# A test-time-training layer with a gated feed-forward on one core: VectorE's second gate half moved behind the second pick, and each rectified half waits for its own gate half

## The chip, the cores and the metric

One Trainium2 chip, of which the program uses one core. The metric is device time in microseconds of one execution. The time before is the median of three runs.

## The reference, cut to what matters

For `x` of shape (2, 4096, 512): `xn = layernorm(x)`. A recurrent layer with a state `W` of 512 x 64 (learning rate 0.01) runs over the 4096 positions of each batch: from `h = layernorm(xn)*gamma + beta` it makes keys, queries (64 wide) and values (512 wide), and

```python
def step(W, qkv):
    q_t, k_t, v_t = qkv
    y_t = jnp.einsum('bds,bs->bd', W, q_t)
    pred = jnp.einsum('bds,bs->bd', W, k_t)
    err = pred - v_t
    W = W - TTT_LR * err[:, :, None] * k_t[:, None, :]
    return (W, y_t)
...
xr = mu_r * x + (1.0 - mu_r) * x_prev
xk = mu_k * x + (1.0 - mu_k) * x_prev
r = jax.nn.sigmoid(jnp.einsum('btc,dc->btd', xr, W_r))
k = jnp.einsum('btc,dc->btd', xk, W_k)
k_act = jnp.square(jax.nn.relu(k))
out = r * jnp.einsum('btc,dc->btd', k_act, W_v)
```

The result is `x + (xn + y) * silu(out)`, where the lower part takes `xn` as its `x`. All is float32.

## The kernel before, in words

The 8192 rows are 32 tiles of 256 rows, taken in turn from the two batches, so that two recurrences run side by side. A tile is two chunks of 128 rows (j = 0, 1). Within a chunk the recurrence is solved at once: a triangular 128 x 128 system is built from the keys and its inverse is made by doubling. That inverse takes six levels. At each level i VectorE "picks" (`pick_factors`, L1025, instruction L1029: it reads the sum in `x_ps` and masks it into `ypick`), TensorE multiplies (`couple_blocks`, into `a_ps`), ScalarE copies that out (`turned_blocks`, tile `turn`), VectorE transposes the other factor (`flip`, L1018), and TensorE adds the product into `x_ps` (`double_blocks`, L1436). Then comes the next pick.

Float32 products are made from pairs: each operand is split into a rounded high part (by ScalarE) and the remainder, the low part (by VectorE, helper at L840, or by GpSimd), and three products are summed (`split_mm`, L1261). So every operand has a "high" and a "low" instruction; `gate_low(t, m)` is the low part of one half (m = 0 or 1, two of four channel chunks) of the gate rows `xrT`. It reads `act32` (named `act` in the profile).

The tile `act32` is used twice. First it holds the mixed gate rows, read by `gate_low`. Then `relu(t, m)` on ScalarE (L664) writes the rectified key rows of the feed-forward into half m of it, so the rectified half must wait until the gate low part has read that half. The wait is on the semaphore `xr_lo`, which each `gate_low` raises by one.

Everything is ordered by hand: each engine has a `step(t)` that issues its work for tile t, with the tail of tile p = t-1 and the head of tile n = t+1 between it. The first and the last tile have orders of their own. Thirty tiles (t = 1 to 30) use the common `step`; those from 3 on run in a loop of two tiles a turn. Each engine takes its instructions strictly in its order; a wait holds all that is behind it.

The part that the change touches, for tile t, on each engine:

- TensorE: `couple_blocks(t, 1)`, four transposes of the next tile (`xn_transposes(n, 0)`, L1295), state and output of the previous tile (`s_and_y(p, 0)`), `double_blocks(t, 1)`, twelve products of the feed-forward keys (`k_half(t, 1, 0)`), `couple_blocks(t, 2)`, `xn_transposes(n, 1)`, twelve more (`k_half(t, 1, 1)`), `double_blocks(t, 2)`, `s_and_y(p, 1)`, `couple_blocks(t, 3)`, then the gate products `r_half`.
- What these wait for: `couple_blocks(t, i)` for pick i; `double_blocks(t, i)` for the turned copy and the flip; `xn_transposes(n, 1)` for `relu(t, 0)`; `s_and_y(p, 1)` for the state's low part (`s_low(p, 0)`) and for `y_added(p, 0)`, which empties `y_ps`; `s_and_y(p, 0)` for `qg_low(p)`; `r_half(t, 0, 0)` for both gate low parts.
- VectorE: `qg_low(p)`, `masked_rest(t)` (L1023), then the stretch that the change reorders, then pick 3, `xn_rebuilt(p, 1)` (L1076), the statistics of a later tile (L884, L891), pick 4.
- ScalarE: `transposed(n, 0)`, `s_high(p, 0)`, `relu(t, 0)`, `turned_blocks(t, 2)`, `squared(t, 0)`, `transposed(n, 1)`, `relu(t, 1)`, `turned_blocks(t, 3)`.
- GpSimd: `at_low(t)` (L433), then `output(p, 0)`, which waits for `y_added(p, 0)` and multiplies and adds (L448, L450), then `act_low(t, 0)` and `act_low(t, 1)` (L442), `xn_low(n)` (L415), `output(p, 1)`.

Of the kernel before, what the change touches and what calls it, by code (L numbers as in the profile page):

```python
# [58 lines left out]
def build(nc, x, Wkq_t, bkq, Wv_t, bv, columns, Wr_t, Wfk_t, Wfv_t, out):  # L59
# [23 lines left out]
    with ctx:  # L83
# [6 lines left out]
        def sem(name):  # L90
            return ctx.enter_context(nc.semaphore(name))
# [137 lines left out]
        xr_lo = sem("xr_lo")  # L229
# [79 lines left out]
        def bank(t, what):  # L309

            return f_ps[(t.par + (what in SECOND)) % 2]
# [10 lines left out]
        def states(p, j):  # L322

            closing = isinstance(p.pair, int) and p.off == NT - 1
            return p.nth(J, j) - closing
# [202 lines left out]
        def _(act):  # L528
# [130 lines left out]
            def relu(t, m):  # L659
                act.wait_ge(k_mm, t.nth(2, m + 1))  # L660
                if not (isinstance(t.pair, int) and t.off < 1):
                    act.wait_ge(act_lo, t.nth(2, 0))
                act.wait_ge(xr_lo, t.nth(2, 2))
                nc.scalar.activation(act32[:, 2 * m:2 * m + 2], bank(t, f"k{m}").rearrange("p (c q) -> p c q", c=2), ACT.Relu).then_inc(relu_ev, 1)  # L664

            def squared(t, m):
# [131 lines left out]
            t = Tile(0, NT - 1)  # L798
            p = t + -1
# [32 lines left out]
        def _(dve):  # L832
# [5 lines left out]
            def rest(out_, in_, hi):  # L838

                return V.tensor_tensor(out_, in_, hi.bitcast(F32), ALU.subtract)  # L840
# [62 lines left out]
            def carry_over(n):  # L903

                before = n + -1
                dve.wait_ge(xt_ev, before.nth(J, 2))
                V.tensor_copy(carry[before.par], xt[:, :, TT:TT + 1]).then_inc(carried, 1)
# [21 lines left out]
            def low(n, m, own, dst, hi, lo):  # L929

                part = slice(m * HC, (m + 1) * HC)
                dve.wait_ge(hi, n.nth(2, m + 1))
                rest(dst[1][:, part], own[:, part], dst[0][:, part]).then_inc(lo, 1)
# [11 lines left out]
            def gate_mix(n, m):  # L945
                mixed(n, m, 0, xr_part, act32, xr_mix)

            def gate_low(n, m):
                low(n, m, act32, xrT, xr_hi, xr_lo)

            def kq_rows(t):

                dve.wait_ge(kq_back, t.nth(1, 1))
                dve.wait_ge(kept, t.nth(1, 1))
                if not (isinstance(t.pair, int) and t.off < 1):
                    dve.wait_ge(at_lo, t.nth(1, 0))
                f = bank(t, "kq")
                for j in range(J):
                    last = V.scalar_tensor_tensor(kq32[:, j], f[:, TT + j * C:TT + (j + 1) * C], st_keep[t.par][:, 2, j:j + 1],
                                                  bias_kq, ALU.mult, ALU.add)  # L960
                last.then_inc(kq_ev, 1)
                dve.wait_ge(kq_ev, t.nth(1, 1))
                rows = blocks(t.par)
                for j in range(J):
                    k32 = kq32[:, j, 0:DS].unsqueeze(1).to_broadcast([P, 2, DS])
                    last = rounded(rows[:, j, K_HI2], k32)
                rounded(rows[:, :, K_HI], kq32[:, :, 0:DS]).then_inc(kn_hi, 1)
                rounded(qn[:, :, 0:DS], kq32[:, :, DS:KQ]).then_inc(qn_hi, 1)
                dve.wait_ge(kn_hi, t.nth(1, 1))
                for j in range(J):  # L970
                    k32 = kq32[:, j, 0:DS].unsqueeze(1).to_broadcast([P, 2, DS])
                    last = rest(rows[:, j, K_LO2], k32, rows[:, j, K_HI2])
                last.then_inc(kn_lo, 1)
                dve.wait_ge(qn_hi, t.nth(1, 1))
                rest(qn[:, :, DS:KQ], kq32[:, :, DS:KQ], qn[:, :, 0:DS]).then_inc(qn_lo, 1)
# [39 lines left out]
            def flip(t, i):  # L1015

                dve.wait_ge(picked, t.nth(LEVELS, i))
                V.transpose(lastT, ypick[:, 1]).then_inc(flipped, 1)  # L1018
# [7 lines left out]
            def pick_factors(t, i):  # L1026

                dve.wait_ge(x_up, t.nth(LEVELS, i - 1))
                V.tensor_tensor(ypick, x_ps[:, 0:C].unsqueeze(1).to_broadcast([P, 2, C]), pick[:, i - 1],  # L1029
                                ALU.mult).then_inc(picked, 1)  # L1030
                if i <= FLIPS:
                    flip(t, i)

            def inverse_done(p):

                dve.wait_ge(x_up, p.nth(LEVELS, LEVELS))
                V.tensor_tensor(ypick, x_ps[:, 0:C].unsqueeze(1).to_broadcast([P, 2, C]), pick[:, LEVELS],
                                ALU.mult).then_inc(t_done, 1)

            def t_low(p):  # L1040
                dve.wait_ge(t_hi, p.nth(1, 1))
                for j, whole in ((1, ypick[:, 1]), (0, b_ps[:, 0:C])):
                    last = V.scalar_tensor_tensor(inv[1][:, j], whole, -LR, inv[0][:, j].bitcast(F32),
                                                  ALU.mult, ALU.subtract)
                last.then_inc(t_lo, 1)
# [14 lines left out]
            def s_low(p, j):  # L1060
                dve.wait_ge(sc_hi, states(p, j + 1))
                rest(s_lo[p.par], s_ps[p.par], s_hi[p.par]).then_inc(sc_lo, 1)
# [16 lines left out]
            def y_added(p, j):  # L1079
                dve.wait_ge(y_mm, p.nth(J, j + 1))  # L1080
                dve.wait_ge(xn_again, p.nth(J, j + 1))
                V.tensor_tensor(o[:, j], y_ps, o[:, j], ALU.add).then_inc(y_add, 1)  # L1082
# [9 lines left out]
            def step(t, main=True, prev=True, nxt=True, begun=False, ahead=True):  # L1092

                p, n = t + -1, t + 1
                if prev:
                    inverse_done(p)
                if main and not begun:
                    kq_rows(t)
                if prev:
                    t_low(p)  # L1100
                if main and not begun:
                    v_rows(t, 0)
                if nxt:
                    carry_over(n)
                if prev:
                    xn_rebuilt(p, 0)
                if nxt and not begun:
                    normalise(n)
                if prev:
                    bg_low(p)  # L1110
                if main and not begun:
                    masked(t)
                    v_rows(t, 1)
                if begun:
                    masked_rest(t)
                    stats(n)
                    gate_mix(t, 0)
                    gate_mix(t, 1)
                    pick_factors(t, 2)
                if prev:  # L1120
                    qg_low(p)
                if main and not begun:
                    masked_rest(t)
                if main:
                    gate_low(t, 0)
                    gate_low(t, 1)
                if begun:
                    normalise(n)
                if nxt:
                    first_column(n)  # L1130
                if main and not begun:
                    pick_factors(t, 2)
                if prev:
                    s_low(p, 0)
                    y_added(p, 0)
                if main:
                    pick_factors(t, 3)
                if begun:
                    weight_low(4, (1,))
                if prev:  # L1140
                    xn_rebuilt(p, 1)
                if ahead and not begun:
                    stats(t + 2)
                if main:
                    pick_factors(t, 4)
                if prev:
                    y_added(p, 1)
                if nxt:
                    key_mix(n, 0)
                if main:  # L1150
                    pick_factors(t, 5)
                if prev:
                    s_low(p, 1)
                if nxt:
                    key_mix(n, 1, (CC - 2,))
                if main:
                    pick_factors(t, 6)
                if nxt:
                    key_mix(n, 1, (CC - 1,))
                    key_low(n, 0)  # L1160
                if main:
                    gated_mix(t, 0)
                if nxt:
                    key_low(n, 1)
                    gate_mix(n, 0)
                if main:
                    gated_mix(t, 1)
                if nxt:
                    gate_mix(n, 1)
                if begun:  # L1170
                    stats(t + 2)
# [51 lines left out]
            t = Tile(0, NT - 1)  # L1223
            p = t + -1
# [492 lines left out]
```

## Time and profile before

| what | value |
|---|---|
| median of three runs | 1169.44 us (1168.8 to 1169.82) |
| the profiled execution's own time | 1168.62 us |
| its span in the profile | 1166.8 us |
| mean granted TensorE clock | 0.996 of full speed |
| TensorE busy | 1145.1 us, 98% of the span |
| VectorE busy | 980.1 us, 84% |
| ScalarE busy | 662.4 us, 57% |
| GpSimd busy | 574.8 us, 49% |

The busy share of TensorE counts matmuls whose ends are modelled and overlap, so a gap of a few tenths of a microsecond hardly shows in it. The starts of its matmuls show such a gap; the chain of waits shows what they waited for.

### The profile page before, as it was taken

What the parts mean: (1) busy time and instruction counts of PE and PEld (TensorE: products, weight loads), DVE (VectorE), ACT (ScalarE), POOL (GpSimd) and SP (SyncE); (2) the same over time, 40 slices, a digit from 0 to 9 for tenths busy, and PEclk for the clock granted to TensorE, in tenths of its full rate; (3) what the DMA queues carried; (4) which work ended last, traced back from release to release, by engine and by line L of the source; (5) the groups of instructions that cost most, each with busy time, mean ns of one, the idle gap of its engine ahead of it and who ended that gap; (6) DMA issues with size and microseconds to landing.
All of it is one profiled execution on the core that took longest, in us unless ns stands there. A gap on an engine that the chain in (4) does not pass through costs nothing.

```text
span 1166.8 us, 21404 instructions
## 1 busy us (share of the span) xinstructions
PE 1145.1 (98%) x6777; PEld 1000.5 (86%) x6777; DVE 980.1 (84%) x2117; ACT 662.4 (57%) x1466; POOL 574.8 (49%) x629
## 2 busy tenths in 40 slices
PE   7799999999999999999999999999999999999998
PEld 6688888888888888888888888888888888888886
DVE  8788888888888888888888888888888888888885
ACT  7555556555566555555555665555655555555553
POOL 2644455545555444555454555445564445554534
PEclk9899999999999999999999999999999999999999
DMA  5111110111101111101111101111011111011000
GB/s 201 37 46 55 46 53 22 45 54 45 54 20 52 45 54 45 54 18 54 45 54 45 45 27 45 54 45 54 18 54 45 54 45 54 18 54 45 32 31 37
DMA packets 29797, 55.39 MB, mean 47 GB/s; under 512 B 2384, under 2 KB 3024, under 8 KB 29776
## 3 DMA queue, kind: packets, MB, share of 16 engines
q1 hardware_dynamic: 28800, 54.53, 12.9%
q10 hardware_dynamic: 976, 0.60, 0.2%
q8 instruction: 10, 0.16, 0.1%
q14 instruction: 11, 0.09, 0.0%
HBM read 38.35 MB, written 16.78 MB: 47 GB/s over the span
## 4 chain that ended last, share of the span: by engine, by line
PE 77%; DVE 20%; issue 3%; ACT 0%; POOL 0%; POOLq 0%; DVEq 0%
PE f_ps L1261 55%; PE y_ps L1261 6%; PE a_ps L1261 5%; DVE z L1023 5%; DVE xrT_lo L840 4%; PE s_ps L1497 3%; PE x_ps L1436 3%; DVE qg L840 2%; PE f_ps L1295 1%; DVE ypick L1029 1%; DVE ypick L998 1%; DVE ypick L1011 1%; PE b_ps L1405 1%; PE a_ps L1405 1%; DVE kq L1000 1%
## 5 line engine op out<-in xcount | busy, mean ns | idle before, releaser
L427 POOL TENSOR_TENSOR v_lo<-v,v_hi 128x512 fp32r<-128x512 f32 x64 | 83.0, 1297 | 327.3 <-ACT v_hi L536 327.3
L1261 PE MATMUL f_ps<-xkT_hi,wfk_lo 128*128 128x256 f32 x512 | 150.0, 293 | 0.5 <-DVE v L981 0.5
L1029 DVE TENSOR_TENSOR ypick<-x_ps,pick 128x256 f32<-128x256 f32 x160 | 67.9, 425 | 92.3 <-PE x_ps L1436 89.5
L1261 PE MATMUL f_ps<-xkT_hi,wfk_hi 128*128 128x256 f32 x512 | 144.6, 282 | 0.0
L1261 PE MATMUL f_ps<-xkT_lo,wfk_hi 128*128 128x256 f32 x512 | 144.6, 282 | 0.0
L448 POOL TENSOR_TENSOR o<-o,g 128x512 f32<-128x512 f32 x62 | 86.0, 1387 | 104.9 <-DVE o L1082 104.9
L924 DVE SCALAR_TENSOR_TENSOR mix<-xt,rest_mu,mix 128x256 f32<-128x256 f32 x128 | 118.4, 947 | 7.3 <-ACT mix L536 7.3
L536 ACT ACTIVATE turn<-a_ps 128x128 f32<-128x128 f32 x192 | 55.4, 289 | 105.9 <-PE a_ps L1261 104.9
L1261 PE MATMUL f_ps<-wr_hi,xrT_lo 128*128 128x512 f32 x256 | 112.2, 438 | 0.0
L1261 PE MATMUL f_ps<-wfv_hi,actT_lo 128*128 128x512 f32 x256 | 108.3, 423 | 0.1
L1261 PE MATMUL f_ps<-wv_hi,xnT_lo 128*128 128x512 f32 x256 | 107.6, 420 | 0.0
L415 POOL TENSOR_TENSOR xnT_lo<-xt,xnT_hi 128x1024 fp32r<-128x1024 f32 x31 | 68.3, 2204 | 78.7 <-ACT xnT_hi L536 78.7
L442 POOL TENSOR_TENSOR actT_lo<-act,actT_hi 128x512 fp32r<-128x512 f32 x64 | 89.5, 1399 | 34.8 <-ACT actT_hi L672 34.4
L1261 PE MATMUL f_ps<-wr_lo,xrT_hi 128*128 128x512 f32 x256 | 101.1, 395 | 0.0
L1261 PE MATMUL f_ps<-wfv_lo,actT_hi 128*128 128x512 f32 x256 | 100.7, 393 | 0.0
L1261 PE MATMUL f_ps<-wv_lo,xnT_hi 128*128 128x512 f32 x256 | 100.6, 393 | 0.0
L1261 PE MATMUL f_ps<-wv_hi,xnT_hi 128*128 128x512 f32 x256 | 100.3, 392 | 0.0
L1261 PE MATMUL f_ps<-wfv_hi,actT_hi 128*128 128x512 f32 x256 | 99.9, 390 | 0.0
L1261 PE MATMUL f_ps<-wr_hi,xrT_hi 128*128 128x512 f32 x256 | 99.8, 390 | 0.0
L1261 PEld LDWEIGHTS f_ps<-xkT_hi,wfk_lo 128*128 128x128 f32 x512 | 97.7, 191 | 0.7 <-DVE v L981 0.7
L1261 PEld LDWEIGHTS f_ps<-xkT_hi,wfk_hi 128*128 128x128 f32 x512 | 97.9, 191 | 0.0
L1261 PEld LDWEIGHTS f_ps<-xkT_lo,wfk_hi 128*128 128x128 f32 x512 | 97.6, 191 | 0.0
(210 smaller groups left out, 3491.3 us busy)
## 6 DMA issues: line engine op xcount, KB each, us to landing
x_in<-x SPq DMA_DIRECT2D x32, 512.0 KB, 3.3
x_res<-x SPq DMA_DIRECT2D x32, 512.0 KB, 4.2
out<-o SPq DMA_DIRECT2D x64, 256.0 KB, 2.0
stage<-Wv_t SPq DMA_DIRECT2D x2, 512.0 KB, 7.5
g<-Wfk_t SPq DMA_DIRECT2D x2, 512.0 KB, 10.8
x_res<-Wfv_t SPq DMA_DIRECT2D x2, 512.0 KB, 13.6
gate_r<-Wr_t SPq DMA_DIRECT2D x1, 512.0 KB, 11.5
o<-Wr_t SPq DMA_DIRECT2D x1, 512.0 KB, 12.4
```

Of the source, the lines that this page charges most:

```text
L415: nc.gpsimd.tensor_tensor(xnT[1], xt[:, :, 1:TT + 1], xnT[0].bitcast(F32), ALU.subtract).then_inc(xnT_lo, 1)
L427: nc.gpsimd.tensor_tensor(v[t.par][1][:, j], v32, v[t.par][0][:, j].bitcast(F32), ALU.subtract).then_inc(v_lo, 1)
L442: nc.gpsimd.tensor_tensor(actT[1][:, half], act32[:, half], actT[0][:, half].bitcast(F32), ALU.subtract).then_inc(act_lo, 1)
L448: nc.gpsimd.tensor_tensor(o[:, j], o[:, j], g[:, p.par, j], ALU.mult).then_inc(gated, 1)
L536: return nc.scalar.activation(out_, in_, ACT.Copy, **kw)
L840: return V.tensor_tensor(out_, in_, hi.bitcast(F32), ALU.subtract)
L924: last = V.scalar_tensor_tensor(own[:, c], xt[:, c, 0:TT], rest_mu[:, mu, c:c + 1], own[:, c], ALU.mult, ALU.add)
L1023: V.tensor_tensor(z[:, 2:LEVELS + 1], z_sum.unsqueeze(1).to_broadcast([P, LEVELS - 1, C]), couple[:, 2:LEVELS + 1], ALU.mult).then_inc(z_c ...
L1029: V.tensor_tensor(ypick, x_ps[:, 0:C].unsqueeze(1).to_broadcast([P, 2, C]), pick[:, i - 1], ALU.mult).then_inc(picked, 1)
L1261: return nc.tensor.matmul(out_, lhsT, rhs, start=start, stop=stop)
L1436: nc.tensor.matmul(x_ps[:, 0:C], lastT, ox, start=False, stop=False, skip_group_check=True).then_inc(x_up, 1)
L1497: return nc.tensor.matmul(s_ps[p.par], lhsT, rhs, start=False, stop=False, skip_group_check=True)
```

## The change

In VectorE's common step, pick 2 with its flip, the state's low part and `y_added(p, 0)` now stand between `gate_low(t, 0)` and `gate_low(t, 1)`; `first_column(n)` stays behind `gate_low(t, 1)` and so moves with it. On ScalarE, `relu(t, 0)` waits until the first gate low part of its tile is made, `relu(t, 1)` until the second is; before, both waited for the second.

```diff
@@ relu(t, m), ScalarE
                 act.wait_ge(k_mm, t.nth(2, m + 1))
                 if not (isinstance(t.pair, int) and t.off < 1):
                     act.wait_ge(act_lo, t.nth(2, 0))
-                act.wait_ge(xr_lo, t.nth(2, 2))
+                act.wait_ge(xr_lo, t.nth(2, m + 1))
@@ step(t), VectorE
                     masked_rest(t)
                 if main:
                     gate_low(t, 0)
+                if main and not begun:
+                    pick_factors(t, 2)
+                if prev:
+                    s_low(p, 0)
+                    y_added(p, 0)
+                if main:
                     gate_low(t, 1)
                 if begun:
                     normalise(n)
                 if nxt:
                     first_column(n)
-                if main and not begun:
-                    pick_factors(t, 2)
-                if prev:
-                    s_low(p, 0)
-                    y_added(p, 0)
                 if main:
                     pick_factors(t, 3)
```

VectorE in the common step before, from the low part of `qg` on (`xrT_lo` is the gate low part, `x2` for its two halves; the first `ypick` row is pick 2, the next pick 3; `o<-y_ps` is `y_added`):

```order
L840 TENSOR_TENSOR qg<-b_ps,qg 64x512 [waits qg_hi]
L1023 TENSOR_TENSOR z<-z_sum,couple 128x640 [waits z_done]
L840 TENSOR_TENSOR xrT_lo<-act,xrT_hi 128x512 [waits xr_hi] x2
L914 COPY xt<-carry 128x4 [waits xr_mix,carried]
L1029 TENSOR_TENSOR ypick<-x_ps,pick 128x256 [waits x_up]
L1018 STREAM_TRANSPOSE turn<-ypick 128x128 [waits picked]
L840 TENSOR_TENSOR s_lo<-s_ps,s_hi 128x512 [waits sc_hi]
L1082 TENSOR_TENSOR o<-y_ps,o 128x512 [waits xn_again,y_mm]
L1029 TENSOR_TENSOR ypick<-x_ps,pick 128x256 [waits x_up]
```

Ahead of pick 2 stand both gate low parts and the copy of the first column. VectorE in the same place now:

```order
L840 TENSOR_TENSOR qg<-b_ps,qg 64x512 [waits qg_hi]
L1023 TENSOR_TENSOR z<-z_sum,couple 128x640 [waits z_done]
L840 TENSOR_TENSOR xrT_lo<-act,xrT_hi 128x512 [waits xr_hi]
L1029 TENSOR_TENSOR ypick<-x_ps,pick 128x256 [waits x_up]
L1018 STREAM_TRANSPOSE turn<-ypick 128x128 [waits picked]
L840 TENSOR_TENSOR s_lo<-s_ps,s_hi 128x512 [waits sc_hi]
L1082 TENSOR_TENSOR o<-y_ps,o 128x512 [waits xn_again,y_mm]
L840 TENSOR_TENSOR xrT_lo<-act,xrT_hi 128x512 [waits xr_hi]
L914 COPY xt<-carry 128x4 [waits xr_mix,carried]
L1029 TENSOR_TENSOR ypick<-x_ps,pick 128x256 [waits x_up]
```

One gate low part now stands ahead of pick 2; the other and the copy stand between `y_added` and pick 3. No instruction is added or dropped. In the first tile's step, which has its own place for pick 2 and no previous tile, and in the last tile's, VectorE's order is as it was.

ScalarE in the common step, the same rows before and now (the two `act<-f_ps` rows are the rectified halves; only the count of `xr_lo` that the first waits for differs):

```order
L536 ACTIVATE s_hi<-s_ps 128x512 [waits s_mm]
L664 ACTIVATE act<-f_ps 128x512 [waits xr_lo,act_lo,k_mm]
L536 ACTIVATE turn<-a_ps 128x128 [waits xT_mm]
L672 ACTIVATE actT_hi<-act 128x512 [waits kv_mm,relu_ev]
L674 ACTIVATE act<-act 128x512 [waits act_hi]
L536 ACTIVATE xt<-f_ps 128x4x128 [waits xt_mm]
L664 ACTIVATE act<-f_ps 128x512 [waits xr_lo,act_lo,k_mm]
```

Nothing moved on ScalarE, TensorE, GpSimd or SyncE.

## Rows read from the trace of the kernel before

**Rows 1.** The page: span, TensorE's busy line, and the chain by engine.

```profile
span 1166.8 us, 21404 instructions
...
PE 1145.1 (98%) x6777; PEld 1000.5 (86%) x6777; DVE 980.1 (84%) x2117; ACT 662.4 (57%) x1466; POOL 574.8 (49%) x629
...
PE 77%; DVE 20%; issue 3%; ACT 0%; POOL 0%; POOLq 0%; DVEq 0%
```

**Rows 2.** The chain that ended last, in order of time: start, length (us), what.

```profile
74.83 0.49 PE a_ps L1261 x2
...
533.39 0.94 DVE xrT_lo L840
...
534.46 0.68 DVE xrT_lo L840
...
535.25 0.44 DVE ypick L1029
...
535.73 0.49 PE a_ps L1261 x2
536.22 0.44 PE f_ps L1295 x4
...
540.62 0.22 PE a_ps L1261 x2
...
1103.01 0.49 PE a_ps L1261 x2
```

**Rows 3.** Who waited for whom: total us, times, longest.

```profile
ACT act L664 <- DVE xrT_lo L840: 39.8, 32, 1.3
...
PEld a_ps L1261 <- DVE ypick L1029: 15.9, 35, 5.5
```

**Rows 4.** Timeline of TensorE at `couple_blocks(t, 2)`: start, length (us).

```profile
535.38 0.28 PE L1261 MATMUL f_ps<-xkT_lo,wfk_hi 128*128 128x256 f32 x1
535.73 0.49 PE L1261 MATMUL a_ps<-ypick,z 128*128 128x128 f32 x2
536.05 0.60 PE L1295 MATMUL f_ps<-ident,xn 128*128 128x128 f32 x4
536.41 0.36 PE L1261 MATMUL f_ps<-xkT_hi,wfk_lo 128*128 128x256 f32 x1
536.61 0.28 PE L1261 MATMUL f_ps<-xkT_hi,wfk_hi 128*128 128x256 f32 x1
```

**Rows 5.** Timeline of TensorE earlier in that tile, `couple_blocks(t, 1)` to `double_blocks(t, 1)`.

```profile
530.67 0.28 PE L1261 MATMUL f_ps<-xkT_lo,wfk_hi 128*128 128x256 f32 x1
530.79 0.39 PE L1261 MATMUL a_ps<-ypick,z 128*128 128x128 f32 x2
...
531.46 0.50 PE L1261 MATMUL y_ps<-s_hi,qg 128*128 128x512 f32 x1
531.79 0.40 PE L1261 MATMUL y_ps<-s_lo,qg 128*128 128x512 f32 x1
...
533.86 0.38 PE L1436 MATMUL x_ps<-turn 128*128 128x128 f32 x2
```

**Rows 6.** Timeline of VectorE (the first row is of the tile before).

```profile
514.76 1.78 DVE L840 TENSOR_TENSOR xkT_lo<-mix,xkT_hi 128x512 fp32r<-128x512 f32 x1
...
530.71 0.69 DVE L840 TENSOR_TENSOR qg<-b_ps,qg 64x512 fp32r<-64x512 f32 x1
...
535.94 0.65 DVE L840 TENSOR_TENSOR s_lo<-s_ps,s_hi 128x512 fp32r<-128x512 f32 x1
536.52 0.68 DVE L1082 TENSOR_TENSOR o<-y_ps,o 128x512 f32<-128x512 f32 x1
538.35 0.42 DVE L1029 TENSOR_TENSOR ypick<-x_ps,pick 128x256 f32<-128x256 f32 x1 [1.16 <-PE x_ps L1436]
```

**Rows 7.** Timeline of ScalarE: the state's high part and the first rectified half.

```profile
533.37 0.60 ACT L536 ACTIVATE s_hi<-s_ps 128x512 fp32r<-128x512 f32 x1 [1.12 <-PE s_ps L1497]
535.25 0.60 ACT L664 ACTIVATE act<-f_ps 128x512 f32<-128x512 f32 x1 [1.28 <-DVE xrT_lo L840]
```

**Rows 8.** Timeline of GpSimd.

```profile
514.63 1.36 POOL L450 TENSOR_TENSOR o<-o,x_res 128x512 f32<-128x512 f32 x1
...
537.27 1.29 POOL L448 TENSOR_TENSOR o<-o,g 128x512 f32<-128x512 f32 x1 [3.29 <-DVE o L1082]
538.64 1.29 POOL L450 TENSOR_TENSOR o<-o,x_res 128x512 f32<-128x512 f32 x1
```

## The prediction

> **What bounds the kernel now.** I read the page first. TensorE is busy 98% of the span and has 77% of the chain that ended last, but VectorE has 20% of it [rows 1]. So TensorE is nearly full, and somewhere it still hands the chain to VectorE. The chain in order of time shows where: in every common tile VectorE works through the two gate low parts (0.94 and 0.68 us), then pick 2 (0.44 us), and then TensorE goes on with `couple_blocks(t, 2)` [rows 2]. The table of waits agrees: the weight loads of `a_ps<-ypick` wait 15.9 us in 35 cases for VectorE's pick (5.5 of them once, in the first tile). It also has ScalarE's rectified half waiting 39.8 us in 32 cases for a gate low part [rows 3]. So what bounds a tile is TensorE's own work plus one short stall at `couple_blocks(t, 2)`.
>
> **The size of that stall.** It is read from the starts of TensorE's instructions, because their ends are modelled. The last feed-forward product ahead of the coupling starts at 535.38, the second one behind the transposes at 536.61 [rows 4]: 1.23 us. Without a stall this stretch is a product (0.12, from 530.67 to 530.79 [rows 5]), the coupling pair (0.22, as at 540.62), four transposes (0.44) [both rows 2] and one more product (0.12): 0.90 us. The stall is 1.23 - 0.90 = **0.33 us**. Two other readings bound it. The gap that is plainly empty is 535.73 - (535.38 + 0.12) = 0.23 us [rows 4, 5]. The chain's own figures give 0.49 - 0.22 = 0.27 us for the longer coupling, and 535.73 - (535.38 + 0.28) = 0.07 us ahead of it [rows 2, 4], together 0.34 us. I take 0.33. The reading by ends is almost the same, and 0.23 leaves out the time in which the array fills again. The coupling has 0.49 us in the chain from the first common tile (74.83) to the last (1103.01) [rows 2], thirty tiles at a spacing of (1103.01 - 74.83)/29 = 35.45 us.
>
> **The change, part by part.** I keep the times of the tile shown.
>
> *Pick 2 goes ahead of the second gate low part.* The first gate low part ends at 533.39 + 0.94 = 534.33 [rows 2]. Pick 2 also needs `double_blocks(t, 1)`, which starts at 533.86 and ends at 534.24 [rows 5], so the pick starts at about 534.36 and ends at 534.80. It used to end at 535.69 [rows 2]. TensorE could take the coupling at 535.38 + 0.12 = 535.50. The pick is then some 0.7 us early; the stall goes whole.
>
> *`relu(t, 0)` waits for the first gate low part only.* This is not a side matter. `xn_transposes(n, 1)` waits for it. Today it runs from 535.25 to 535.85 [rows 7], 0.2 us ahead of the transposes at 536.05 [rows 4]. With the new wait it starts when the first low part is there (534.4; ScalarE is free from 533.97 [rows 7]) and ends at 535.0. The transposes will want it at 535.50 + 0.22 = 535.72. It is 0.7 us early. ScalarE's 39.8 us of waiting shrink, which is worth nothing by itself.
>
> *State low part and `y_added` go 0.9 us earlier.* They follow the pick as before, at 0.69 and 1.27 us from its start (535.94 and 536.52 against 535.25 [rows 2, 6]): now from 535.05 and 535.63, ending at 536.3. What they wait for is there: the state's high part ends at 533.97 [rows 7]. `s_and_y(p, 1)` on TensorE, which waits for both, comes after twelve more products, so this is cover and no gain. GpSimd's `output(p, 0)` starts at 536.4 instead of 537.27 [rows 8]. Its stores and the next load go 0.9 us earlier too; the wait of neither stands in the chain, so nothing is counted.
>
> *The second gate low part and the first column go behind them.* Costed at nothing on the path, and the cover is pick 3's wait. Today VectorE idles 1.16 us ahead of pick 3, which starts at 538.35 when TensorE's sum is there [rows 6]; with the stall gone that is 538.02. The low part can start at 536.24. Its shortest price is its own 0.68 us [rows 2]. Its longest is the 1.78 us that the same shape took for the key rows at 514.76, beside GpSimd's L450 [rows 6, 8]. With the copy's 0.1 us, pick 3 is free at 537.0 or at 538.1, and the second is late by 0.1 us. Even that is hidden: pick 3 ends at 538.6, and `couple_blocks(t, 3)` comes at 540.62 - 0.33 = 540.29 [rows 2]. I take the short one, since the low part is queued straight behind `y_added`, while GpSimd today starts 0.07 us after `y_added` ends (537.20 and 537.27 [rows 6, 8]). If the cover were gone, every microsecond of the low part would be 30 us. `relu(t, 1)` and `r_half` also wait for it; neither is due before 537.9, and the late one at 538.0 costs ScalarE 0.2 us ahead of a turn copy due after 540.3.
>
> Row 514.76 shows the long price as a block. The VectorE instruction starts 0.13 us after GpSimd's, and ends at 516.54, 0.55 us after GpSimd's end (514.63 + 1.36 = 515.99) [rows 6, 8]. The Trainium skill, page "SBUF — State Buffer", section "Who interferes with whom", says that an instruction of VectorE with two inputs in SBUF and one of GpSimd that reads SBUF exclude each other, and that whichever is first holds the port for its whole length. By that rule the moved low part costs 0.68 us if it is first and about 1.8 us if `output(p, 0)` is first. The trace agrees at the place just named.
>
> *First and last tile.* VectorE's order there is untouched. `relu` may start earlier in them, behind other work of ScalarE: 0.
>
> **Sum.** 30 x 0.33 = 9.9 us. The profiled execution took 1168.62 us, so 1158.7 on its scale. The median of the runs is 1169.44, 0.8 us above it, which gives **1159.5 us**. With 0.23 the same sum is 6.9 us and 1162.5; with 0.34 it is 10.2 and 1159.2. A measurement of this kernel tells 0.2%, about 2.3 us, from no change.
>
> **The rivals.**
>
> *A. Only the empty gap comes back (or a small wait stays at the spot).* For it: 0.10 us of my 0.33 is the refill, which no idle row shows. Against it: the chain's reading by ends has it as well. 1162.5 us.
>
> *B. More than the stall.* The next tight spot is the first product with `qg`: its low part ends at 530.71 + 0.69 = 531.40, the product starts at 531.46 and is 0.10 us longer than the next [rows 5, 6]. If a less disturbed order let this go too, 30 x 0.10 = 3 us more: 1156.5. Against it: everything ahead of this spot is as before.
>
> *C. The port eats it.* Place: VectorE between `y_added` and pick 3. If GpSimd's two instructions (1.29 us each, back to back from 536.4 [rows 8]) block first the low part and then the column copy, the low part ends at 537.7 + 0.5 = 538.2, the copy at about 539.1, pick 3 at 539.5. The coupling at 540.29 is still 0.8 us away, so it takes about 1.1 us more to eat the gain (0.33 us a tile): 1169.4, within 0.2%. By the port rule of the Trainium skill ("SBUF — State Buffer", "Who interferes with whom") a blocked instruction waits for one GpSimd instruction and not for a row of them, which speaks against this; the trace agrees in that L840 at 514.76 outlived one only.
>
> *D. Slower: the rectified half stays tied to the second low part.* Place: `relu(t, 0)`, L664. If its wait came to the second low part after all (a count that stands one higher, or an instruction of ScalarE ahead of it that now waits for late work), it would start at 536.9 and end at 537.5, and the transposes due at 535.72 would stall 1.8 us a tile: 30 x (1.8 - 0.33) = 44 us more, 1213 us. It decides as soon as the half ends after 536.05 (0.33 us late). Against it: `xr_lo` rises once per half, so for m = 0 the count asked is the first one's; and ahead of it ScalarE is done at 533.97 [rows 7].
>
> *E. The change doesn't do what it says.* The order of instructions shows the move in the common steps, loop included, so I give this no chance of its own.
>
> **How the numbers follow.** Forecast 0.82; A 0.06; B 0.05; C 0.04; D 0.03. Faster: 0.82 + 0.06 + 0.05 = 0.93; same 0.04; slower 0.03. The range reaches to A above and most of the way to B below: 1157.0 to 1162.8. It leaves out C and D and part of B; the rest of the 0.2 is for what I have not seen.
>
> **What would show it.** In the profile of the changed kernel the spacing of tiles on TensorE should be 35.12 us instead of 35.45. The coupling behind `k_half(t, 1, 0)` should have 0.22 us in the chain, and follow the last product by 0.12 us. The waits of `a_ps<-ypick` should fall from 15.9 us to 6 or less, and VectorE's share of the chain to near the first and last tiles' part. Pick 2 should start right behind one `xrT_lo`, at an instant with no idle time. The second `xrT_lo` should take 0.65 to 0.7 us, with idle time of about 1 us left ahead of pick 3. GpSimd's L448 should show a longer first instruction where it waits for it. `relu(t, 0)` should end 0.6 us or more ahead of the transposes. I am wrong if a new wait of TensorE shows in each tile: at the transposes for `act`, at `couple_blocks(t, 3)`, or at `s_and_y(p, 1)`.

## The result, and the profile after

The changed kernel takes **1159.12 us** (median of four runs, 1158.91 to 1159.43) against 1169.42 us before (four runs). The ratio is 0.9913, with a 95% interval of 0.9897 to 0.9928, so the change saves 8 to 12 us. The forecast was 1159.5 us, with a range of 1157.0 to 1162.8.

The profiled execution took 1159.43 us with a span of 1157.6 us, 9.2 us less than before. The page and the table of waits of the changed kernel (span, busy line, chain by engine; total us, times, longest):

```profile
span 1157.6 us, 21404 instructions
...
PE 1138.3 (98%) x6777; PEld 999.5 (86%) x6777; DVE 1005.0 (87%) x2117; ACT 662.1 (57%) x1466; POOL 585.7 (51%) x629
...
PE 96%; DVE 3%; issue 0%; ACT 0%; POOL 0%; POOLq 0%; DVEq 0%
...
ACT act L664 <- DVE xrT_lo L840: 20.7, 31, 0.7
PEld a_ps L1262 <- DVE ypick L1029: 7.9, 5, 5.5
```

VectorE had 20% of the chain before [rows 1] and has 3% now, and that is the first and last tiles. The coupling's weight loads waited in 35 cases [rows 3]; five are left, none of them in a common tile. They sum to 7.9 us, where the forecast said 6 or less: the first and last tiles had more of it than the one wait of 5.5 us that it counted. The line numbers of TensorE's code are one higher, as the file is a line longer. VectorE's busy time went up by 25 us although it does the same work; this is explained below.

The chain of the changed kernel around pick 2, the counterpart of [rows 2]:

```profile
530.30 0.22 PE x_ps L1437 x2
530.52 1.43 PE f_ps L1262 x12
531.95 0.22 PE a_ps L1262 x2
532.17 0.44 PE f_ps L1296 x4
```

The coupling has 0.22 us where it had 0.49 [rows 2], and no piece of VectorE stands ahead of it. TensorE's starts say the same (timeline of TensorE, changed kernel):

```profile
531.67 0.28 PE L1262 MATMUL f_ps<-xkT_lo,wfk_hi 128*128 128x256 f32 x1
531.79 0.39 PE L1262 MATMUL a_ps<-ypick,z 128*128 128x128 f32 x2
532.01 0.60 PE L1296 MATMUL f_ps<-ident,xn 128*128 128x128 f32 x4
532.37 0.36 PE L1262 MATMUL f_ps<-xkT_hi,wfk_lo 128*128 128x256 f32 x1
532.57 0.28 PE L1262 MATMUL f_ps<-xkT_hi,wfk_hi 128*128 128x256 f32 x1
```

From the last product ahead of the coupling to the second behind the transposes it is 532.57 - 531.67 = 0.90 us, against 1.23 us in [rows 4]. That is the 0.33 us forecast. The offsets of TensorE's instructions from the start of their tile agree within a few hundredths up to this place; the whole gain appears here. The coupling of the first common tile starts at 74.91 and that of the last at 1093.99, a spacing of 35.14 us against 35.45.

VectorE in that tile (timeline, changed kernel), the counterpart of [rows 6]:

```profile
529.60 1.22 DVE L840 TENSOR_TENSOR xrT_lo<-act,xrT_hi 128x512 fp32r<-128x512 f32 x1
530.85 0.43 DVE L1029 TENSOR_TENSOR ypick<-x_ps,pick 128x256 f32<-128x256 f32 x1
...
532.12 0.67 DVE L1082 TENSOR_TENSOR o<-y_ps,o 128x512 f32<-128x512 f32 x1
532.72 0.67 DVE L840 TENSOR_TENSOR xrT_lo<-act,xrT_hi 128x512 fp32r<-128x512 f32 x1
533.31 1.26 DVE L914 COPY xt<-carry 128x4 f32<-128x4 f32 x1
534.48 0.41 DVE L1029 TENSOR_TENSOR ypick<-x_ps,pick 128x256 f32<-128x256 f32 x1
```

and GpSimd and ScalarE beside it (L433 is `at_low`):

```profile
528.95 1.32 POOL L433 TENSOR_TENSOR ak<-kq,ak 128x256 fp32r<-128x256 f32 x1
...
532.87 1.67 POOL L448 TENSOR_TENSOR o<-o,g 128x512 f32<-128x512 f32 x1 [2.60 <-DVE o L1082]
```

```profile
530.93 0.60 ACT L664 ACTIVATE act<-f_ps 128x512 f32<-128x512 f32 x1 [0.67 <-DVE xrT_lo L840]
```

Three things are to be seen. Pick 2 starts right behind one gate low part and ends 0.5 us ahead of the coupling. The first rectified half ends at 531.53, 0.48 us ahead of the transposes. And the moved copy of the first column, four elements wide, takes 1.26 us where it took 0.16: it starts while GpSimd's L448 is at work and ends about 0.03 us after that does (532.87 + 1.67 = 534.54). L448 itself has 1.67 us instead of 1.29 [rows 8], as the second gate low part was first there. So pick 3, ahead of which VectorE idled 1.16 us [rows 6], now has no idle time. The lengths of both low parts and of the copy are the same in all thirty tiles, to 0.01 us. Over the kernel the copies take 38.1 us where they took 5.1, more than all the busy time that VectorE gained.

### The profile page after: what moved, and what is told of

Same layout as the page of the kernel before. It is cut to its first block, busy times and chain, and to the rows that moved or that the text cites. A ratio compares the mean times of both kernels' runs of the same rounds, so it can differ in the third digit from the quotient of the medians.

```text
span 1157.6 us, 21404 instructions
## 1 busy us (share of the span) xinstructions
PE 1138.3 (98%) x6777; PEld 999.5 (86%) x6777; DVE 1005.0 (87%) x2117; ACT 662.1 (57%) x1466; POOL 585.7 (51%) x629
## 4 chain that ended last, share of the span: by engine, by line
PE 96%; DVE 3%; issue 0%; ACT 0%; POOL 0%; POOLq 0%; DVEq 0%
PE f_ps L1262 65%; PE y_ps L1262 9%; PE s_ps L1498 6%; PE a_ps L1262 5%; PE x_ps L1437 4%; PE f_ps L1296 2%; PE b_ps L1467 2%; PE b_ps L1406 1%; PE a_ps L1406 1%; PE f_ps L1316 1%; DVE act L924 1%; PE b_ps L1444 0%; DVE bn L884 0%; PE a_ps L1429 0%; DVE z L1023 0%
## 5 line engine op out<-in xcount | busy, mean ns | idle before, releaser
L448 POOL TENSOR_TENSOR o<-o,g 128x512 f32<-128x512 f32 x62 | 97.2, 1568 | 84.4 <-DVE o L1082 84.4
L1029 DVE TENSOR_TENSOR ypick<-x_ps,pick 128x256 f32<-128x256 f32 x160 | 67.5, 422 | 58.5 <-PE x_ps L1437 55.8
```

The source lines that it names most:

```text
L448: nc.gpsimd.tensor_tensor(o[:, j], o[:, j], g[:, p.par, j], ALU.mult).then_inc(gated, 1)
```

## The experiments

The reasons to be tested were these. The stall at `couple_blocks(t, 2)` is all of the gain. The new wait of `relu(t, 0)` is needed for it. The place of the state's low part and `y_added` is free. The cover ahead of pick 3 is real and has a size. The wait for `qg` is the next stall.

| kernel | median us | ratio to before, 95% interval |
|---|---|---|
| new order alone | 1231.78 | 1.0536 (1.052 to 1.0552) |
| new wait alone | 1169.22 | 1.0 (0.9991 to 1.0009) |
| pick 2 ahead of both low parts | 1182.29 | 1.0113 (1.0097 to 1.0128) |
| only pick 2 between the low parts | 1159.59 | 0.9916 (0.9903 to 0.993) |
| own product first | 1156.87 | 0.9895 (0.988 to 0.991) |
| both of the last two | 1156.37 | 0.9889 (0.9874 to 0.9904) |
| two more instructions | 1163.45 | 0.9952 (0.9939 to 0.9966) |
| four more | 1204.98 | 1.0306 (1.029 to 1.0322) |
| tiles shifted, nothing more | 1162.35 | 0.9942 (0.9928 to 0.9956) |
| two more, no tile shifted | 1159.78 | 0.9921 (0.9908 to 0.9935) |
| three more, no tile shifted | 1199.07 | 1.0257 (1.0241 to 1.0272) |
| four more, no tile shifted | 1199.65 | 1.026 (1.0244 to 1.0276) |

**The two halves of the change, each alone.** The new order with the old wait:

```diff
-                act.wait_ge(xr_lo, t.nth(2, m + 1))
+                act.wait_ge(xr_lo, t.nth(2, 2))
```

> The changed order on VectorE, but both rectified halves wait for the second gate low part again (the wait as before). My theory says the new wait of relu(t, 0) carries the gain as much as the move does: the second gate low part ends 1.6 us after the coupling starts, so the half ends near 2.1 us after the transposes xn_transposes(n, 1) are due, and TensorE stalls there in each of thirty tiles: about 1159 + 30 x 2.2 = 1225 us, with an idle row of TensorE at L1296 for ScalarE's act. Rival (the wait is a side matter, the move alone gives the gain): 1159 to 1160 us.

It takes 1231.78 us. TensorE's timeline at the transposes behind the coupling:

```profile
525.43 0.39 PE L1262 MATMUL a_ps<-ypick,z 128*128 128x128 f32 x2
527.90 0.63 PE L1296 MATMUL f_ps<-ident,xn 128*128 128x128 f32 x4 [2.08 <-ACT act L664]
```

and ScalarE's half that they wait for:

```profile
527.15 0.60 ACT L664 ACTIVATE act<-f_ps 128x512 f32<-128x512 f32 x1 [3.25 <-DVE xrT_lo L840]
```

The stall is where rival D put it: 2.47 us from coupling to transposes instead of 0.22, so 2.25 us, where rival D had 1.8 and the expectation 2.2. That is 67.5 us in thirty tiles; measured are 72.7 over the changed kernel. Most of the rest is TensorE's clock. In three of the thirty tiles the granted clock fell to 0.50, the lower of its two levels (1.2 instead of 2.4 GHz), for 3.4 us (from 339.4, 677.3 and 1015.2 us on), each time when TensorE had stood still in the stall and was about to start the transposes. A row of the table by stretches (from and to, length, busy time of PE, PEld, DVE, ACT and POOL, granted clock, DMA share, GB/s):

```profile
340.00:341.00 1.00, 1.00 (x7) 1.00 (x6) 0.00 (x0) 0.97 (x3) 1.00 (x1) 0.50 0.00 0
```

These three tiles are 38.9 us long and the others 37.4, which makes 4.5 us. The other 27 have the same stall at the full clock.

The old order with the new wait (the first edit of the change in the kernel before):

> The order on VectorE as before, only the new wait: relu(t, 0) waits for the first gate low part. My theory: pick 2 still ends as late, the coupling stalls by the same 0.33 us: within 0.2% of before, 1169 us, with relu(t, 0) some 0.8 us earlier. Rival (the late rectified half was the stall or a part of it, as it ended 0.2 us ahead of the transposes): 1159 to 1166 us.

It takes 1169.22 us, the same as before. ScalarE's half is early, and the chain is the old one:

```profile
535.19 0.60 ACT L664 ACTIVATE act<-f_ps 128x512 f32<-128x512 f32 x1 [0.67 <-DVE xrT_lo L840]
```

```profile
535.79 0.43 DVE ypick L1029
...
536.27 0.49 PE a_ps L1261 x2
```

So neither half is worth anything alone: the wait gives nothing, the order costs 62 us over the kernel before, and together they save 10.

**Pick 2 ahead of both low parts.** In the changed kernel:

```diff
-                if main:
-                    gate_low(t, 0)
                 if main and not begun:
                     pick_factors(t, 2)
+                if main:
+                    gate_low(t, 0)
```

> The changed kernel with pick 2 ahead of both gate low parts. My theory: pick 2 gains nothing (it was early already, and now waits for TensorE's sum from double_blocks(t, 1), 0.9 us behind masked_rest), while the first gate low part goes behind pick and flip, ends near 531.9 on the time axis of the changed trace, so relu(t, 0) ends near 532.55 and the transposes due at 532.0 stall 0.6 us a tile: about 1159 + 18 = 1177 us. Rival (only pick 2's time matters): 1159 us. A second rival: the half is less late than I say, 1163 to 1170.

It takes 1182.29 us. VectorE and, under it, ScalarE (timelines):

```profile
504.36 0.42 DVE L1029 TENSOR_TENSOR ypick<-x_ps,pick 128x256 f32<-128x256 f32 x1 [0.89 <-PE x_ps L1437]
...
505.06 0.65 DVE L840 TENSOR_TENSOR xrT_lo<-act,xrT_hi 128x512 fp32r<-128x512 f32 x1
```

```profile
505.82 0.60 ACT L664 ACTIVATE act<-f_ps 128x512 f32<-128x512 f32 x1 [1.76 <-DVE xrT_lo L840]
```

The pick waits 0.89 us for TensorE's sum with nothing to do, and the half is late; the transposes wait for `act` in each tile, 17.7 us in 30 cases. As expected in kind, the cost is 23 us over the changed kernel where I said 18: by TensorE's starts the stretch around the coupling has 1.68 us instead of 0.90, so 0.78 us a tile where I had 0.6. The place between the two low parts is the right one because it serves both: one low part fits into the time until the sum is there.

**Only pick 2 between the low parts.** `s_low(p, 0)` and `y_added(p, 0)` stay behind the second low part and the column copy:

```diff
                     pick_factors(t, 2)
-                if prev:
-                    s_low(p, 0)
-                    y_added(p, 0)
                 if main:
                     gate_low(t, 1)
...
                     first_column(n)
+                if prev:
+                    s_low(p, 0)
+                    y_added(p, 0)
```

> The changed kernel with only pick 2 between the two gate low parts; the state's low part and y_added stay behind the second one and the first column, as before. My theory: both have over 1 us to spare, so 1159 us within 0.1%; the copy of the first column (1.26 us in the changed trace, held by GpSimd's L448) goes back to 0.16 us and about 0.8 us of idle time ahead of pick 3 returns, which is worth nothing. Rival (the earlier state part and y_added carry part of the gain): 1161 us or more. Rival (the blocked copy costs something): below 1158 us.

1159.59 us, the changed kernel's time within its interval. The state part and `y_added` had time enough. The copy is short again, and idle time is back ahead of pick 3 (VectorE's timeline):

```profile
532.67 0.16 DVE L914 COPY xt<-carry 128x4 f32<-128x4 f32 x1
...
534.86 0.42 DVE L1029 TENSOR_TENSOR ypick<-x_ps,pick 128x256 f32<-128x256 f32 x1 [0.84 <-PE x_ps L1437]
```

So the 1.1 us by which the change lengthens each copy cost nothing: they were all cover.

**The next stall.** In `s_and_y(p, 0)` one of the three products with the tile's own values is issued first, and only the two with `qg` behind it wait for `qg`'s low part:

```diff
                 if j == 0:
-                    pe.wait_ge(qg_lo, p.nth(1, 1))
                     pe.wait_ge(v_lo, p.nth(J, 2))
+                    mm(y_ps, bg[1][:, j, 0:C], v_hi_j, True, False)
+                    pe.wait_ge(qg_lo, p.nth(1, 1))
...
-                mm(y_ps, qg[:, 0, j], s_hi[p.par], True, False)
+                mm(y_ps, qg[:, 0, j], s_hi[p.par], j > 0, False)
```

(For j = 0 the two remaining own products close the sum, at its old place.)

> The changed kernel; in s_and_y(p, 0) on TensorE the first of the three products with the tile's own values is issued ahead of the two with qg and does not wait for qg's low part. This tests the second stall, which I read as 0.10 us a tile (the first product with qg starts 0.06 us behind the low part and is 0.10 us longer than the next). If it is a stall: 30 x 0.10 = 3 us less, 1156 us. Rival (the longer first product is only how a product behind transposes looks): 1159 us. The state's sum comes 0.23 us later; if that bound, slower than 1159.

1156.87 us. TensorE's timeline, the last row being `double_blocks(t, 1)`:

```profile
526.30 0.60 PE L1296 MATMUL f_ps<-ident,xn 128*128 128x128 f32 x4
526.66 0.47 PE L1262 MATMUL y_ps<-v_hi,bg_lo 128*128 128x512 f32 x1
526.97 0.39 PE L1262 MATMUL y_ps<-s_hi,qg 128*128 128x512 f32 x1
...
529.05 0.38 PE L1437 MATMUL x_ps<-turn 128*128 128x128 f32 x2
```

and in the changed kernel:

```profile
527.30 0.60 PE L1296 MATMUL f_ps<-ident,xn 128*128 128x128 f32 x4
527.74 0.50 PE L1262 MATMUL y_ps<-s_hi,qg 128*128 128x512 f32 x1
```

From these transposes to `double_blocks(t, 1)` it is now 2.75 us in every tile, against 2.84 to 2.88 in the changed kernel and the one before. So there was a stall of about 0.10 us, and it was there before too. Without it the spacing of tiles is 35.04 us. But the row from which I had its size does not show it: the first product behind the transposes is still 0.08 us longer than the next (0.47 and 0.39), though it has nothing to wait for, as the rival said. The stall is ahead of that product: it starts 0.36 us after the transposes, where it was 0.44. That the two figures are near each other was luck. With the earlier edit added as well:

> The own product first in s_and_y(p, 0), and only pick 2 between the two gate low parts (the state's low part and y_added behind the first column). If the stall with qg is real and the place of the state part is free, this is as the own product first alone: 1156 us. Rival (the blocked column copy matters once the rest is tight): 1155 us or less. Rival (the state part becomes late, since its sum now comes 0.23 us later): 1157 to 1160 us.

1156.37 us (1156.17 to 1156.7), the fastest kernel here, 1.1% below the one before. Whether it beats the own product first alone (1156.77 to 1157.28) by the 0.5 us between the medians is not settled: the intervals of the two ratios overlap.

**How much cover is there ahead of pick 3?** More instructions of VectorE (statistics of 512 elements, 0.6 us each, results unused; they are extra work) between `y_added` and the second gate low part:

```diff
                 if main:
+                    for i in range(2 if prev else 0):
+                        V.bn_stats(extra[:, i], act32[:, HC:CC].rearrange("p c q -> p (c q)"))
                     gate_low(t, 1)
```

> The changed kernel with two more VectorE instructions (statistics over 512 elements, 0.64 us each, results unused) between y_added and the second gate low part in each common tile. Pick 3 then ends 1.0 to 1.3 us later than now. My theory: its deadline is couple_blocks(t, 3), 1.6 us after pick 3 ends now, so still hidden: 1159 to 1160 us. Rival (pick 3, or relu(t, 1) behind the late low part, is already near the path): 30 us or so more, 1170 to 1195.

> The same with four such instructions, 2.5 us. My theory: the cover of 1.6 us (and VectorE's 0.8 us of idle time ahead of pick 4) is used up, couple_blocks(t, 3) stalls by 0.9 to 1.3 us a tile: 1186 to 1200 us, with an idle row of TensorE at the coupling. Rival (more cover than I see, since the waits further down absorb it): below 1170 us.

Both missed: 1163.45 us for two, 1204.98 for four. The page of the run with two showed no stall of that size, but matmuls of 512 columns that were each a little longer. The unused results lie in a tile of 48 bytes (96 in the run with four) that I had put among the others, which moved all behind it. So the next four kernels separate the two. First the tile alone:

```diff
         bn = sb("bn", [P, J, 6])
+        extra = sb("extra", [P, 2, 6])
```

> The changed kernel with only the 48-byte result tile of the two-instruction run put in among the tiles, and never written: it moves every tile behind it by 48 bytes. The run with two more instructions cost 4.3 us against the changed kernel where I expected under 1, and its matmuls with 512 columns stand 0.233 us apart instead of 0.228. Theory one (the shifted addresses cost TensorE a part): 1161 to 1163 us. Theory two (all of the 4.3 us is the late pick 3): 1159 us.

It takes 1162.35 us, 3.2 us more than the changed kernel. It is also 2.6 us more than the next kernel, which ran on the same chip with two instructions more and no shift. Then the instructions with their tile put last:

> Two more instructions between y_added and the second gate low part, with their result tile put last, so that no other tile moves. Theory one (addresses plus a pick 3 that just touches its deadline, 0.06 us at the coupling): 1160 to 1161.5 us. Theory two (all of it is the late pick 3): 1163.4 us. My first margin (1.6 us of cover) would have it at 1159.1.

> Three more instructions (1.9 us) with no tile moved. If two just reach the deadline of couple_blocks(t, 3), each further one costs its whole 0.63 us in each of thirty tiles: about 1160.5 + 19 = 1180 us. If waits further down absorb part: below 1172.

> Four more instructions (2.5 us) with no tile moved: 1160.5 + 38 = 1199 us if each one past the deadline costs its whole length, and 1203 or more if the shifted addresses had no part in the 1205 us of the run with four.

1159.78, 1199.07 and 1199.65 us. Two are hidden whole, as first said: from the second coupling to the third it is 4.62 us in each tile, as in the changed kernel. But three cost not 19 us more but 39, and a fourth adds nothing. The steps are GpSimd's. VectorE with two more:

```profile
532.71 1.27 DVE L1134 BATCH_NORM_STATS2 extra<-act 128x6 f32<-128x512 f32 x2
533.90 0.82 DVE L841 TENSOR_TENSOR xrT_lo<-act,xrT_hi 128x512 fp32r<-128x512 f32 x1
534.64 1.26 DVE L915 COPY xt<-carry 128x4 f32<-128x4 f32 x1
535.81 0.41 DVE L1030 TENSOR_TENSOR ypick<-x_ps,pick 128x256 f32<-128x256 f32 x1
```

GpSimd beside it:

```profile
532.87 1.30 POOL L449 TENSOR_TENSOR o<-o,g 128x512 f32<-128x512 f32 x1 [2.60 <-DVE o L1083]
534.25 1.62 POOL L451 TENSOR_TENSOR o<-o,x_res 128x512 f32<-128x512 f32 x1
```

and the same two engines with three more:

```profile
513.05 1.86 DVE L1134 BATCH_NORM_STATS2 extra<-act 128x6 f32<-128x512 f32 x3
514.82 1.60 DVE L841 TENSOR_TENSOR xrT_lo<-act,xrT_hi 128x512 fp32r<-128x512 f32 x1
516.35 1.24 DVE L915 COPY xt<-carry 128x4 f32<-128x4 f32 x1
517.50 0.41 DVE L1030 TENSOR_TENSOR ypick<-x_ps,pick 128x256 f32<-128x256 f32 x1
```

```profile
513.20 1.30 POOL L449 TENSOR_TENSOR o<-o,g 128x512 f32<-128x512 f32 x1 [2.60 <-DVE o L1083]
514.58 1.29 POOL L451 TENSOR_TENSOR o<-o,x_res 128x512 f32<-128x512 f32 x1
515.83 1.72 POOL L443 TENSOR_TENSOR actT_lo<-act,actT_hi 128x512 fp32r<-128x512 f32 x1
```

The low part and the copy are each held by the instruction of GpSimd that runs when they come, and end just behind it (the low part 0.55 us, the copy some 0.03 us). So each has to pass GpSimd between two of its instructions. With none added, the low part goes ahead of the first (L448) and the copy passes behind it. With two, the low part passes between the first (which ends at 534.17) and the second, and the copy behind the second (535.87). With three, the low part has missed that place, passes behind the second (515.87), and the copy behind the third (517.55). Pick 3 starts 2.7 us after the second coupling in the changed kernel (534.48 - 531.79), 4.0 with two and 5.4 with three (517.50 - 512.11), one step of GpSimd apart each time. The third coupling is due 4.6 us after the second, and the pick itself takes 0.41 us, so only the last case stalls it. The timeline of TensorE with three more shows the two couplings:

```profile
512.11 0.39 PE L1265 MATMUL a_ps<-ypick,z 128*128 128x128 f32 x2
...
517.97 0.49 PE L1265 MATMUL a_ps<-ypick,z 128*128 128x128 f32 x2 [1.07 <-DVE ypick L1030]
```

With four, both pass at the same places as with three, and the time is the same. The forecast of 1199 us for four was thus met for the wrong reason, and the 1180 us for three missed: I had counted each instruction by its length.

## Why the prediction was right

*The bound and its size.* Right. The stall was 0.33 us by TensorE's starts, and the same stretch is 0.33 us shorter. Thirty of them are 9.9 us; the span fell by 9.2, the medians by 10.3. The spacing fell by 0.31 us and not 0.33. From the transposes ahead of it to `double_blocks(t, 1)` a tile takes 2.84 us or, in ten of the thirty tiles now, 2.88; before, the stall was shorter by that 0.04 us where it came (1.19 us for the stretch instead of 1.23), and now it shows in the spacing, 35.10 to 35.19 us.

*Pick 2's time.* Off by 0.2 us. I took the end of the first gate low part from its share of the chain (0.94 us), and the chain leaves out of it both what overlaps its neighbours and the 0.13 us between the two low parts in [rows 2], which were a hint. Its own length is 1.22 us in both traces (533.31 to 534.53 in the one before), and pick 2 starts 0.94 us ahead of the coupling instead of 1.14. The 0.7 us by which I had it early was 0.5. The 1.22 us are themselves a block, which I overlooked: GpSimd's `at_low` ends at 528.95 + 1.32 = 530.27, and the low part 0.55 us after it, at 530.82, just as the row at 514.76 ended 0.55 us after GpSimd's. In the kernel with pick 2 ahead of both, the same low part takes 0.65 us.

*The new wait of `relu(t, 0)`.* Right: necessary, and 0.48 us early where I said 0.7, for the same reason. Undone, it costs 72.7 us over the changed kernel; the 44 us that rival D put above the kernel before were 62, as the stall was 2.25 us and not 1.8 and the clock fell in three tiles.

*The state part and `y_added`.* Right that this is cover and no gain: without the move the time is the same.

*Cost of the second low part and the column copy.* The low part was the short one, 0.67 us, as forecast, and ahead of GpSimd by 0.15 us (532.72 and 532.87). The copy was mis-sized: 0.1 us in my term, 1.26 us measured, because it came while GpSimd's L448 was at work. I had this block only in rival C. The idle time of about 1 us that I expected ahead of pick 3 is therefore not there. The sum did not suffer, as there was cover left: pick 3 would have had to start more than 4.1 us behind the second coupling to hold up the third, and starts at 2.7, so 1.4 us are to spare.

*Rival A* (0.23 us a tile) is out: the stretch is shorter by the whole 0.33 us, and the median 3.4 us below the 1162.5 that it named. *Rival B* named a real stall, which the change leaves as it was; the kernel with an own product first shows it, though not in the row from which it was sized. *Rival C* is the mechanism of the kernels with added instructions. The case that I worked out for it, the low part held by GpSimd's first instruction and the copy by the second, is the one with two added. I had 0.8 us left there between the end of pick 3 and the third coupling. It was 0.2 (536.40 less 535.81 + 0.41), mostly since the low part in turn lengthens GpSimd's second instruction, to 1.62 us, and since pick 2 stands 0.2 us later. I also had the rest smooth, with the gain gone 1.1 us further on. In fact it is a step, and the cover ends between two and three added instructions (1.27 and 1.86 us) ahead of the low part. What I held against this rival, that an instruction waits for one of GpSimd and not for a row, the traces bear out, but it was no argument: low part and copy each wait for one. As for the copy by itself: L448 ends at 534.54 and the copy 0.03 us behind it, at 534.57. That agrees with the port rule of the Trainium skill, page "SBUF — State Buffer", section "Who interferes with whom", which has the loser wait for the other's whole instruction. This copy has one input; that section counts copies in too, in their two-port modes, and whether it ran in one is not shown by any run here.

## What to carry to other kernels

Where one engine's order holds two results for two waiters, put each result just ahead of its own waiter and cut the wait of the other to what it reads: here both edits were needed, and each alone gave nothing or did harm. Price a stall from the starts of the waiting engine's instructions, and an instruction from its own row, not from its share of the chain. Cover beside GpSimd comes in steps of its instructions (1.3 us here), so the last tenths of it can cost a whole step. And a new tile in the middle of memory can by itself cost more than the thing that is measured: here 3.2 us, where two added instructions cost 0.7.

## What the runs showed of the hardware

A copy of four elements a partition on VectorE took 1.26 us beside a GpSimd instruction of 1.67 us and 0.16 us without one. Where GpSimd issues back to back, a waiting VectorE instruction gets through between two of its instructions: with two added, GpSimd's first ended at 534.17 and its second started at 534.25, and the gate low part ended at 534.72, within the second, which then took 1.62 us instead of 1.29. A gate low part of 128x512 took 0.65 to 0.68 us by itself and 1.22 us beside `at_low`.

Behind a stall of TensorE of about 2.2 us the granted clock fell to 0.50 for 3.4 us in three tiles of thirty and stayed at 1.00 in the others.

A shift of most tiles by 48 bytes cost 3.2 us. The groups by line, for the kernel with the shift:

```profile
L1263 PE MATMUL f_ps<-xkT_hi,wfk_hi 128*128 128x256 f32 x512 | 142.3, 278 | 0.0
...
L1263 PE MATMUL f_ps<-wr_hi,xrT_hi 128*128 128x512 f32 x256 | 101.7, 397 | 0.0
```

and for the changed kernel:

```profile
L1262 PE MATMUL f_ps<-xkT_hi,wfk_hi 128*128 128x256 f32 x512 | 144.6, 282 | 0.0
...
L1262 PE MATMUL f_ps<-wr_hi,xrT_hi 128*128 128x512 f32 x256 | 99.9, 390 | 0.0
```

The matmuls of 512 columns became longer (390 to 397 ns) and those of 256 columns shorter (282 to 278). Six of the former take 1.41 us in the chain instead of 1.39. With two instructions added and no shift the means are 391 and 282 ns again. What in the addresses does it is open; it was not tried which tile matters.
